# Leaving out TensorE products that nothing reads, in a statically ordered two-layer perceiver kernel

**Profile.** One profiled execution on the slowest core, in us unless ns is written; L12 is line 12 of the kernel. 1 busy time (PEld: TensorE's weight loads), 2 busy tenths in 40 slices (PEclk: granted clock), 3 DMA queues, 4 the chain that ended last, 5 costly groups with the idle time before them and its releaser, 6 DMA issues.

```text
span 881.2 us, 28093 instructions
## 1 busy us (share of the span) xinstructions
PE 799.9 (91%) x9774; PEld 635.9 (72%) x9774; DVE 638.7 (72%) x2233; ACT 608.5 (69%) x1995; POOL 605.9 (69%) x837
## 2 busy tenths in 40 slices
PE   7898898999897999998889989998888999998997
PEld 4667676677665878876657777876566889887886
DVE  2776767776765788877695787877876976756675
ACT  4993868787776577767668568786688875773332
POOL 6589877777888877778968753359888645347342
PEclk9999999999998999999998999999999999999999
DMA  8934220121242354313113255313151346768786
GB/s 240 268 104 135 76 69 26 50 52 47 63 152 63 108 165 120 105 58 99 33 45 126 78 155 154 108 36 112 45 176 45 104 133 190 225 191 256 241 286 222
DMA packets 73241, 109.34 MB, mean 124 GB/s; under 512 B 9232, under 2 KB 53392, under 8 KB 72976
## 3 DMA queue, kind: packets, MB, share of 16 engines
q1 hardware_dynamic: 69264, 99.68, 37.6%
q0 software_dynamic: 3840, 7.87, 2.9%
HBM read 92.04 MB, written 15.48 MB: 122 GB/s over the span
## 4 chain that ended last, share of the span: by engine, by line
PE 46%; DVE 17%; POOL 15%; issue 9%; ACT 6%; DMA 5%; SPq 1%; POOLq 0%; DVEq 0%; ACTq 0%
PE bank L1267 7%; PE bank L1162 6%; PE bank L1275 6%; PE bank L1155 5%; POOL rows L1079 4%; PE bank L1222 4%; PE bank L1175 3%; PE bank L1131 3%; PE bank L1124 2%; DVE heads L1452 2%; DMA yb<-made,row 2%; DVE P L1429 2%; ACT P L1310 1%; ACT PT L1321 1%; PE bank L1183 1%
## 5 line engine op out<-in xcount | busy, mean ns | idle before, releaser
L1321 ACT COPY PT<-bank 128x512 f32<-128x512 f32 x256 | 150.4, 597 | 16.4 <-PE bank L1162 14.2
L1162 PE MATMUL bank<-cst,P 128*128 128x128 f32 x1024 | 153.4, 280 | 4.1 <-ACT P L1313 1.2
L1310 ACT ACTIVATE P<-P,nmax 128x257 f32<-128x257 f32 x256 | 131.6, 518 | 22.4 <-DVE nmax L1429 21.7
L1313 ACT ACTIVATE P<-bank,nmax 128x257 f32<-128x257 f32 x256 | 124.1, 492 | 30.7 <-DVE nmax L1433 30.0
L1162 PEld LDWEIGHTS bank<-cst,P 128*128 128x128 f32 x1024 | 115.4, 143 | 37.0 <-issue 19.5
L1429 DVE CUSTOM_DVE_ANT_0 P<-bank,maskb 128x257 f32<-128x257 f32 x256 | 111.5, 477 | 17.0 <-PE bank L1155 16.7
L1155 PE MATMUL bank<-KT,spread 32*128 32x257 f32 x1024 | 93.1, 433 | 21.5 <-DVE nmax L1429 3.4
L1433 DVE TENSOR_REDUCE nmax<-bank 128x1 f32<-128x257 f32 x256 | 95.6, 413 | 17.6 <-PE bank L1155 17.4
L1267 PE MATMUL bank<-xgT,blob 128*128 128x128 f32 x704 | 94.1, 280 | 4.9 <-issue 3.3
L1275 PE MATMUL bank<-blob,hT 128*128 128x128 f32 x648 | 89.5, 280 | 4.8 <-DVE hT L1600 4.1
L1267 PEld LDWEIGHTS bank<-xgT,blob 128*128 128x128 f32 x704 | 84.5, 192 | 12.4 <-issue 8.0
(11 more groups left out here) (152 smaller groups left out, 1849.8 us busy)
## 6 DMA issues: line engine op xcount, KB each, us to landing
blob<-blob_in SPq DMA_DIRECT2D x58, 578.0 KB, 5.2
blob<-blob_in SPq DMA_DIRECT2D x46, 384.0 KB, 3.6
ctxT<-ctx_in SPq DMA_DIRECT2D x32, 512.0 KB, 4.0
maskb<-bias SPq DMA_DIRECT2D x52, 129.0 KB, 2.8
xg<-rows SPq DMA_DIRECT2D x88, 64.0 KB, 2.9
made<-yt SPq DMA_DIRECT2D x88, 64.0 KB
bias<-hT SPq DMA_DIRECT2D x13, 129.0 KB, 2.8
hT<-mask_in SPq DMA_DIRECT2D x13, 128.5 KB, 2.2
```

Of the source, the lines that this page charges most:

```text
L1162: ins = nc.tensor.transpose(ps[:, k * 128:k * 128 + 128], P[s][:, 2 * m + k // 2, (k % 2) * 128:(k % 2) * 128 + 128], ident)
L1310: nc.scalar.activation(P[s][:, m, :], P[s][:, m, :], ACT.Exp, bias=nmax[s][:, m:m + 1], scale=-1.0, accum_out=sums[s][:, m:m + 1]).then_in ...
L1313: nc.scalar.activation(P[s][:, m, :], ps[:, 0:SK], ACT.Exp, bias=nmax[s][:, m:m + 1], accum_out=sums[s][:, m:m + 1]).then_inc(exp_done[s], 1)
L1321: nc.scalar.copy(PT[:, where, m % 2 * 512:m % 2 * 512 + 512], ps[:, :]).then_inc(pt_done[s], 1)
```

**Starting point.**

- median of 3 runs: 890.63 us
- lowest and highest: 886.40 and 894.81 us
- profiled execution: 882.98 us, span 881.2 us
- mean granted TensorE clock: 0.992
- TensorE matmul busy: 799.9 us (91%)
- TensorE weight load busy: 635.9 us (72%)
- VectorE, ScalarE, GpSimd busy: 638.7, 608.5, 605.9 us

**Computes.**

```python
def reference(x, ctx_1024, mask, ...):
    x = x + _L0_xattn_ref(_layernorm(x), ctx_1024, ctx_1024, mask, ...)   # 16 heads of 8, 257 keys
    x = x + _L0_attn_ref(_layernorm(x), ...)                              # causal, with line bias
    x = x + _L0_ffn_ref(_layernorm(x), ...)                               # 8 experts of 256, top 2
    x = x + _L1_xattn_ref(_layernorm(x), ctx_1024, ctx_1024, ...)
    x = x + _L1_attn_ref(_layernorm(x), ...)
    x = x + _L1_ffn_ref(_layernorm(x), ...)                               # 8 experts of 512, top 2
    return x
```

**Patch.** The products of the identity with itself are no longer issued, and the function that counted them is gone. The orders, the banks, all semaphores and all other instructions stay the same.

```diff
-IDLE, FILLED = 0.4, 0.9
...
-def idle_before(names, by_start, start, slots, occ, nbank, frees, frees_k):
-
-    warm, free, bank_free = {}, BEGIN, [BEGIN] * 8
-    for x in by_start:
-        kind, n, m, e = names[x]
-        if e == PE:
-            t = max([free] + [bank_free[slots[x][k]] for k in range(nbank[x])])
-            if nbank[x] and kind not in TILED and start[x] - t > IDLE:
-                warm[kind, n, m] = int((start[x] - t) * FILLED / MM)
-            free = start[x] + occ[x]
-        if frees[x] >= 0:
-            for k in range(nbank[frees[x]]):
-                if frees_k[x] in (-1, k):
-                    bank_free[slots[frees[x]][k]] = start[x] + occ[x] + 0.1
-    return warm
...
-    warm = idle_before(names, by_start, start, slots, occ, nbank, frees, frees_k)
...
-    orders, bank_of, place_of, warm = build_order()
+    orders, bank_of, place_of = build_order()
...
-                for _ in range(warm.get(step, 0) if have_constants else 0):
-                    nc.tensor.matmul(ps[:, 0:128], ident, ident, start=True, stop=True)
```

More of the change, by code:

```diff
@@ L517, in build_order @@
             held[places[x]] = (j, m // 2)
-    return orders, banks, place_of, warm
+    return orders, banks, place_of
 STICK = 1.3707
```

**Predicted.** The prediction took the chain of waits as the bound, 46% of the span over TensorE, the rest through VectorE, GpSimd and ScalarE. 890.6 us minus 6 gain plus 2 loss gave 887 us, range 876 to 899.

**After the run.** New time over old: 1.0087, so slower.

The kernel without the products takes 896.57 us (median of 19 runs, 886.98 to 901.61) against 889.77 us before (19 runs, 881.92 to 896.75). The ratio is 1.0087 with a 95% interval of 1.0061 to 1.0113. So it is slower, by 0.87%, which is 7.7 us. Ratios and intervals here compare fast runs only and are not the quotient of the two medians, which are 6.8 us apart. The forecast was 887 us in a range of 876 to 899: the median lies inside the range, but the time moved the other way.

What follows compares the result with a forecast made beforehand.

Steps and rivals of the forecast that it cites:

- The term of the loss, 2 us: Without the products TensorE is less active between 66 and 88 us; half clock there priced at 2 us on the chain.
- one more or a longer one between 66 and 88 us: Half-clock spell expected in that stretch; some 7 us cost TensorE about 3.5 us of work, partly hidden behind GpSimd.
- The term of the gain, 6 us: Where inputs are already there, the products delay the step behind them; removing them gives back about 6 us.
- often reaches them late and goes on late: Idle time just before the products is only 0.1 us, so TensorE was taken to be often late there.
- The lower bound of 2.3 us: The chain passes through two product groups, 0.67 and 1.58 us; together the least gain expected, 2.3 us.
- The strongest way to slower: Idle stretches in several places bring four further half-clock spells, 3.5 us each, against 2.3 us gain: 902 us.
- the class "within 1%": Outcome class for the whole kernel's time: no change beyond 1%, chance 0.50; faster 0.27, slower 0.23.
- the fall of the clock near 268 us: After a stretch with TensorE busy 0.79 of 2 us, the granted clock fell from 1.00 to 0.50.

**Why the prediction was wrong.**

The prediction said: leaving the products out gives back 6 us, where they delay the step behind them, and costs 2 us by one more spell of half clock; so 887 us, within 1% of before. Measured were 896.57 against 889.77 us, ratio 1.0087 (1.0061 to 1.0113). The mechanism of the loss was named; both terms were mis-sized, the gain too large and the loss too small, and with them the sign. That the median still lies in the range of 876 to 899 us is due to its width and not to the sum.

**Main cause.** Without the products TensorE runs at half clock more often. Over 19 runs of the kernel after the mean granted clock is 0.973, over 35 of the kernel before 0.987 (measured apart from the 19; 13 more on another chip gave 0.986). Worked out as (1 - clock) x time, 24.3 us of TensorE's work are lost in place of 12.0. The kernels that kept some of the products, kept them narrower or added some lie between:

| kernel | mean clock | TensorE work lost, us | ratio to before |
|---|---|---|---|
| before, 91 products | 0.987 | 12.0 | 1 |
| 30 products more | 0.985 | 13.4 | 1.0023 (0.9995 to 1.0051) |
| all but 23 products | 0.979 | 18.3 | 1.0041 (1.0016 to 1.0067) |
| only those 23 products | 0.980 | 18.1 | 1.0048 (1.0012 to 1.0084) |
| 91 products of 2 columns | 0.978 | 20.0 | 1.0052 (1.0024 to 1.0080) |
| after, no products | 0.973 | 24.3 | 1.0087 (1.0061 to 1.0113) |

About 0.6 us of time go with each further us of lost work (7.7 for 12.3; 3.6 for 6.3; 4.6 for 8.0). The products of 2 columns are the cleanest of these: they held TensorE for 26.6 us against 28.4, so that neither order nor delay changed much, and more than half of the loss came all the same.

One and the same program shows it, too. Among the 35 runs of the kernel before, the 12 with a mean clock of 0.989 or more took 884.9 us on average and the 8 with 0.983 or less 892.5 us. A straight line through the 35 gives 0.9 us of time for each us of lost work; lines within each of the kernels, taken together, give 0.7. These are estimates, and what made TensorE late in such a run may also have lowered its clock; but the products cannot be the cause of a difference between runs of one program. And where the same 7 products were missing in two kernels, behind gaps of the same length, TensorE fell 3.1 us further behind in the profile in which the clock halved there, and 0.1 us in the one in which it did not.

**The term of the loss, 2 us, was too small by a factor of about four.** The step that failed is "one more or a longer one between 66 and 88 us", taken as some 7 us at half clock and as all that would come. The spell came where it was forecast, but from 77 to 94 us in the profile, and 75.6 to 96.1 us with only the 23 products of that stretch left out; these 23 alone were worth 3.6 us. As much again was lost elsewhere, which the prediction had priced at nothing: it had counted no spell for the 68 other products. At 176 us, behind two gaps of 1.23 and 0.99 us that 7 products had filled, the clock halved once more and TensorE fell 3.1 us further behind. Not each of the further spells can be laid to a missing product, though. The trace of the kernel after has nine where that of before has two, and four of the nine stand where no product had been for the last 19 us or more; one of these came up at nearly the same matmuls with 121 products in place, too. What stands for the whole is the mean over the runs: an average of 48.6 us at half clock in place of 24.0. The other half of that step, that GpSimd would hide a part, was right: 17 us at half clock are 8.5 us of TensorE's work, and TensorE was 3.0 us further behind at 110 us than at 70 (from 1.3 us ahead to 1.7 behind).

**The term of the gain, 6 us, was 1 to 2 us.** The step that failed is the inference that TensorE "often reaches them late and goes on late" because it idles for only 0.1 us ahead of the products. They are issued as soon as their bank is free, so there is hardly any idle time ahead of them in either case; what tells is when the input of the step behind them arrives, and that shows only as the idle time that is left behind them or appears when they are gone. The lag, which is how much later the same matmul starts than in the profile of the kernel before, shows no gain in the stretches without a spell: between 190 and 250 us 19 products are gone and it stays at 5.2 us; between 110 and 170 us 12 are gone and it grows by 0.4 us. It shrinks at 272 us, by 1.4 us, where 3 products are gone, and near 466 us, where the kernel before has a spell of its own. TensorE was also 1.3 us ahead at 70 us, with 6 products gone; but a kernel that lacks the same 6 was 0.0 us ahead there, so this is not shown to be a gain. With all 91 moved behind the wait, where they do delay, the kernel took 899.22 against 890.69 us, ratio 1.0096 (1.0056 to 1.0136), of which an estimated 2 us are a lower clock: in the gap they cost 1 to 2 us in all, behind it some 6 us more.

**The lower bound of 2.3 us, from two groups of products in the chain of waits,** held half. At the first, 0.67 us, the input came from VectorE later than the products would have ended. TensorE's timeline of the kernel after, the transpose that had stood behind the group:

```profile
73.35 0.30 PE L1185 MATMUL bank<-cst,lp 128*128 128x128 f32 x1 [0.95 <-DVE lp L1467]
```

Without the products it waited 0.95 us, and TensorE's lead over the kernel before shrank from 1.3 to 0.9 us across it. At the second, 1.58 us, the removal did give back 1.4 us, and 1.8 us in the kernel in which only the 23 products were put back; the group had run at half clock there, where 3 products take 1.65 us in place of 0.83. That a chain runs through an instruction does not mean that its removal shortens the chain: the next one in line may be right behind it.

**The strongest way to slower,** four further spells of 3.5 us each against a small gain, had the number of spells nearly right: 12.3 us more of lost work are three and a half such spells. Its 902 us came from counting each in full, where 0.6 to 0.7 us of time went with each us lost. The outcome, slower by 0.87%, lies in the class "within 1%" that had the chance of 0.50.

**A reading with a hole.** The prediction took the fall of the clock near 268 us as what follows a stretch with 0.79 of 2 us busy. The two microseconds behind it, which it does not show, are the emptier ones, with 0.52 of 2 us busy; TensorE idles there for 2.69 us at a stretch, and the clock falls within that idle time. The kernel after has 0.83 of 2 us busy at the same place and still has full clock there; its fall comes at 274.8 us, right behind the same idle time of 2.69 us.

The Trainium skill, in "TensorE: Matmul & The Clock Gate", section "What's actually happening", puts it that "the default state is throttled, and activity releases the throttle". The traces agree: their granted clock has the two levels 0.50 and 1.00, and its mean falls from 0.987 to 0.973 when the products are gone. The Trainium skill, in "TensorE: Matmul & The Clock Gate", section "A second HAM failure mode: psum-queue depth-cycling", describes another kernel, in which TensorE idles only briefly but often and so loses its clock again and again. The trace of the kernel after agrees, with gaps of 0.95 and 1.53 us ahead of the spell at 77 us and of 1.23 and 0.99 us ahead of that at 176. In another profile gaps of 1.24 and 0.97 us passed without a spell, so such gaps don't bring one each time.

**What stays open.** How much of the 7.7 us is the clock can't be told to better than some us: the price of 0.6 us per lost us has a wide interval (for the 2 columns 2.1 to 7.1 us for 8.0). In one profile the lag at 110 us was 2.0 us with the 23 products in place, most of it from a late layer norm of GpSimd, and in that with 121 products it grew by 1.6 us between 70 and 110 us, so single profiles don't settle single spells. Why the narrow products kept a part of the clock isn't shown. A plain delay of TensorE without any loading of weights wasn't tried.

**What to carry to other kernels.**

Work that nothing reads may be paying for itself: before taking filler off TensorE, look at the granted clock of the whole trace and not only at the stretch where the filler is densest, and price every gap that it fills, also gaps of one us. Take the clock from many runs: in one profile the spells fall partly by chance. Whether filler delays anything is read from the step behind it, by what it would wait for, and not from idle time ahead of it or from its place in the chain of waits. In this kernel filler belongs ahead of the wait for the inputs, whole in width; made narrow it cost 0.5%, and behind the wait 1%.

**What was not expected of the hardware.**

The 91 products that move 2 columns hold TensorE for 26.6 us, those that move 128 for 28.4 us; a group of 6 at full clock takes 1.48 and 1.58 us. So here the width is nearly free, and the narrow ones left the mean clock at 0.978 where the wide ones gave 0.987. And 23 products, 0.7% of the span in occupation (46 instructions, 6.1 us), were worth 0.4% of the time.
